# Combine weights of a mixture of experts: spread over the rows by DRAM transfers and multiplied in on GpSimd

**Profiler page.** The page is one execution under the profiler, slowest core; times in us unless marked ns, Lnnn a source line. Parts: engine busy times, 40 slices in busy tenths (PEclk is TensorE's granted clock), DMA queues, the critical chain, the costliest instruction groups (busy, mean ns, idle before and its releaser), DMA issues. The chain is left out here.

```text
span 1243.9 us, 17616 instructions
## 1 busy us (share of the span) xinstructions
PE 1105.5 (89%) x5588; PEld 861.4 (69%) x5588; DVE 874.3 (70%) x2029; ACT 614.6 (49%) x1742; POOL 262.1 (21%) x210
## 2 busy tenths in 40 slices
PE   8789999999699987999999968678988988959895
PEld 3568888888455545777777766567867867848684
DVE  2688796864678756788887467688398497496434
ACT  3235455566367662222222266776575575425334
POOL 1432121200201003111221033433052052060000
PEclk9999999999799997999999989889999999979998
DMA  6000000000400007311100010000000003000001
GB/s 225 1 1 1 1 2 1 1 1 2 115 1 1 1 1 200 101 39 38 39 1 1 1 68 1 1 0 2 1 2 1 1 1 102 3 1 1 1 1 34
DMA packets 38675, 30.90 MB, mean 25 GB/s; under 512 B 19604, under 2 KB 36437, under 8 KB 38327
## 3 DMA queue, kind: packets, MB, share of 16 engines
q1 hardware_dynamic: 38584, 29.77, 8.3%
HBM read 28.72 MB, written 1.05 MB: 24 GB/s over the span
## 5 line engine op out<-in xcount | busy, mean ns | idle before, releaser
L445 ACT ACTIVATE L_prob<-bank,L_nmx 128x128 f32<-128x128 f32 (+1 forms) x256 | 104.9, 417 | 85.7 <-DVE L_nmx L567 85.2
L337 PE MATMUL bank<-wA,L_outT 128*128 128x256 f32 x512 | 134.4, 387 | 0.8 <-DVEq L1892 0.8
L1004 ACT ACTIVATE M_silu<-bank 128x512 f32<-128x512 f32 x52 | 31.1, 597 | 151.2 <-PE bank L969 151.1
L265 PE MATMUL bank<-w_hi,L_xh 128*128 128x512 f32 x192 | 87.2, 454 | 13.1 <-DVE L_xl L507 11.9
L337 PEld LDWEIGHTS bank<-wA,L_outT 128*128 128x128 f32 x512 | 90.8, 195 | 9.1 <-issue 0.9
L564 DVE TENSOR_REDUCE L_mx<-bank 128x1 f32<-128x128 f32 x128 | 37.1, 290 | 84.4 <-PE bank L305 73.4
L314 PE MATMUL bank<-ident,L_prob 128*128 128x128 f32 x384 | 66.2, 283 | 33.2 <-DVE L_prob L574 32.9
L863 DVE TENSOR_REDUCE X_mx<-bank 128x2 f32<-128x512 f32 x128 | 80.3, 683 | 19.5 <-PE bank L793 19.5
L574 DVE TENSOR_SCALAR L_prob<-L_prob,L_rinv 128x128 f32<-128x128 f32 (+1 forms) x256 | 89.2, 391 | 4.6
L482 ACT ACTIVATE L_probT<-bank 128x384 f32<-128x384 f32 x128 | 62.4, 488 | 57.5 <-PE bank L314 55.3
L646 POOL TENSOR_TENSOR L_q_rot<-L_t_cos,L_t_sin 128x512 f32<-128x512 f32 x40 | 51.0, 1275 | 183.3 <-DVEq L545 183.3
(11 more groups left out here) (314 smaller groups left out, 2950.9 us busy)
## 6 DMA issues: line engine op xcount, KB each, us to landing
wA<-in_L_attn_w_qkv SPq DMA_DIRECT2D x4, 1280.0 KB, 13.8
raw_g<-in_L_ffn_wg SPq DMA_DIRECT2D x16, 192.0 KB, 3.8
raw_u<-in_L_ffn_wu SPq DMA_DIRECT2D x16, 192.0 KB, 4.1
raw_d<-in_L_ffn_wd SPq DMA_DIRECT2D x8, 384.0 KB, 4.9
wA<-in_L_ffn_W SPq DMA_DIRECT2D x3, 1024.0 KB, 8.2
wA<-in_L_attn_Wq SPq DMA_DIRECT2D x4, 512.0 KB, 7.3
wA<-in_L_attn_Wo SPq DMA_DIRECT2D x1, 2048.0 KB, 14.4
P_wo_raw<-in_L_attn_w_o SPq DMA_DIRECT2D x1, 2048.0 KB, 7.9
```

Of the source, the lines that this page charges most:

```text
L265: m = pe.matmul(b_proj[u % 2][:, :], x[:, kc, i * P:(i + 1) * P], ww, start=(kc == 0 and z == 0), stop=(kc == KC - 1 and z == 2))
L337: m = pe.matmul(b_y[:, i * C:(i + 1) * C], outT[:, n % 2, i * P:(i + 1) * P], w.wo[:, h, :], start=(h == 0 and i == 0), stop=(h == HQ - 1) ...
L445: m = act.activation(prob[:, n % 3, c0:c1], b_score[n % 2][:, c0:c1], ACT.Exp, bias=nmx[:, n % 4, i:i + 1], scale=scale, accum_out=rsum[:, ...
```

**Old kernel.**

| | before |
|---|---|
| time, median of 3 runs (lowest to highest) | 1244.57 us (1241.15 to 1245.48) |
| span of the profiled execution | 1243.9 us |
| PE busy | 1105.5 us (89%) |
| DVE busy | 874.3 us (70%) |
| ACT busy | 614.6 us (49%) |
| POOL busy | 262.1 us (21%) |
| expert units (first hidden matmul to last low part) | 483.8 to 713.0 us |
| 510 to 660 us: PE, DVE, ACT, POOL busy | 150.0, 131.0, 41.8, 35.5 us |
| 510 to 660 us: granted clock of PE | 1.00 |
| 485 to 505 us: moved by DMA | 308 GB/s |

**Computes.**

```python
scores = jax.nn.sigmoid(x @ gate_w)
topk_w, topk_i = jax.lax.top_k(scores, TOP_K)
topk_w = topk_w / (jnp.sum(topk_w, axis=-1, keepdims=True) + 1e-20)
combine = jnp.sum(jax.nn.one_hot(topk_i, N_EXP, dtype=topk_w.dtype) * topk_w[..., None], axis=1)
g = jnp.einsum('td,edf->tef', x, wg)
u = jnp.einsum('td,edf->tef', x, wu)
act = jax.nn.silu(g) * u
routed = jnp.einsum('tef,efd,te->td', act, wd, combine)
shared = jax.nn.silu(hidden_states @ sg) * (hidden_states @ su) @ sd
return routed + shared
```

**Change tried.** The combine weights are no longer split into bf16 parts. In unit 3 TensorE turns them (eight fp32 transposes, into two banks), ScalarE copies the 32 x 1024 result to SBUF, and SyncE stores it to DRAM. For each chunk SyncE then loads a 128 x 1024 tile in which each row is a copy of the weights of its expert (two broadcast transfers, three tiles in turn, 512 KB a chunk). GpSimd multiplies the product by that tile (`weigh`), between VectorE's product and ScalarE's `high`; the selection matmul and VectorE's second multiply are gone. The routing moves to units 0 and 1, with the top-6 search ahead of the first product. GpSimd's low parts of the weights are issued one tensor per unit after `weigh`, and the weight loads of a group stand in SyncE's queue ahead of the row loads of every third chunk. The tile `sel` and its load are dropped.

```diff
-            for kind in ("p", "g", "u", "w")[0 if n == weighted_from else 1:4 if weighted else 3]:
+            for kind in (before or {}).get(n, ()) + ("g", "u"):
@@ hidden
-        if ("w", n) in self.turn:
-            s, rd = self.turn["w", n]
-            if rd:
-                pe.wait_ge(self.read[s], rd)
-            weights(pe, n, self.bank[s], tok).then_inc(self.filled[s], 1)
@@ high
-        act.wait_ge(self.act_ready, n + 1)
+        if self.weighted(n):
+            act.wait_ge(self.weighed, self.n_weighted(n))
+        else:
+            act.wait_ge(self.multiplied, n + 1)
@@ product
+        if self.weighted(n):
+            to = self.act_f[:, n % 2, :]
+            if self.weighted(n - 2):
+                dve.wait_ge(self.weighed, self.n_weighted(n - 2))
+        else:
+            to = self.act_c[:, n % 3, :]
+            if n >= 3:
+                dve.wait_ge(self.act_lo_ready, n - 2)
+        dve.tensor_tensor(to, self.bank[s][:, :], self.silu[:, n % 2, :], ALU.mult).then_inc(self.multiplied, 1)
+        dve.wait_ge(self.multiplied, n + 1)
+        dve.sem_inc(self.read[s], 1)
+
+    def weigh(self, pool, n, rows):
+
+        pool.wait_ge(self.multiplied, n + 1)
         if n >= 3:
-            dve.wait_ge(self.act_lo_ready, n - 2)
-        if ("w", n) in self.turn:
-            v = self.own.up(dve.tensor_tensor(self.act_f[:, n % 2, :], self.bank[s][:, :], self.silu[:, n % 2, :],
-                                              ALU.mult))
-            dve.wait_ge(self.own.sem, v)
-            dve.sem_inc(self.read[s], 1)
-            s, rd = self.turn["w", n]
-            dve.wait_ge(self.filled[s], rd + 1)
-            dve.tensor_tensor(self.act_c[:, n % 3, :], self.bank[s][:, :], self.act_f[:, n % 2, :], ALU.mult)\
-                .then_inc(self.act_ready, 1)
...
+            pool.wait_ge(self.act_lo_ready, n - 2)
+        pool.tensor_tensor(self.act_c[:, n % 3, :], self.act_f[:, n % 2, :], rows, ALU.mult).then_inc(self.weighed, 1)
@@ row edges of a chunk
+def weight_rows(r):
+
+    edges = sorted({0, P} | {FE * e - P * r for e in range(GCH + 2) if 0 < FE * e - P * r < P})
+    return [((P * r + p0) // FE, p0, p1) for p0, p1 in zip(edges, edges[1:])]
@@ sync
-                for q in range(RAW, NGRP):
-                    sp.wait_ge(lo_ready, q - RAW + 1)
-                    sp.wait_ge(hi_ready, q - RAW + 1)
+                def weights(q):
+                    sp.wait_ge(lo_ready, 3 * (q - RAW + 1))
                     moe_load(sp, A, q, raw, loaded)
+
+                def combine_rows(c):
+
+                    if c == 0:
+                        sp.wait_ge(combT_ready, 2)
+                        sp.dma_start(comb_rows[:, :], combT[:, :]).then_inc(combT_stored, 16)
+                        sp.wait_ge(combT_stored, 16)
+                    if c >= ROWS:
+                        sp.wait_ge(un.weighed, 2 * (c - ROWS + 1))
+                    for e, p0, p1 in weight_rows(c % GCH):
+                        sp.dma_start(row_slots[c % ROWS][p0:p1, :],
+                                     comb_rows[4 * (c // GCH) + e, :].partition_broadcast(p1 - p0))\
+                            .then_inc(rows_loaded[c % ROWS], 16)
+
+                weights(3)
+                weights(4)
+                for c in range(NCH):
+                    if c and c % GCH == 0 and c // GCH + 4 < NGRP:
+                        weights(c // GCH + 4)
+                    combine_rows(c)
@@ tensor
+                def turn_weights():
+                    pe.wait_ge(comb_ready, 1)
+                    for h in range(2):
+                        s, rd = un.turn[f"p{h}", TURN]
+                        pe.wait_ge(un.read[s], rd)
+                        for t in range(4):
+                            m = pe.transpose(bank[s][0:NE, t * P:(t + 1) * P], comb[:, 4 * h + t, :], ident[:, :])
+                        m.then_inc(un.filled[s], 1)
...
-                            pe.wait_ge(lo_ready, q + 1)
+                            pe.wait_ge(lo_ready, 3 * q + 2)
...
+                        if n == TURN:
+                            turn_weights()
+                        un.hidden(pe, n)
@@ scalar
+                    if n == TURN:
+                        for h in range(2):
+                            s, rd = un.turn[f"p{h}", TURN]
+                            act.wait_ge(un.filled[s], rd + 1)
+                            act.activation(combT[:, HT * h:HT * (h + 1)], bank[s][0:NE, :], ACT.Copy)\
+                               .then_inc(combT_ready, 1)
+                            act.wait_ge(combT_ready, h + 1)
+                            act.sem_inc(un.read[s], 1)
@@ vector
-                    for z in range(3):
-                        dve.wait_ge(vown.sem, v)
-                        v = vown.up(dve.tensor_copy(parts[:, :, z, :], comb[:, :, :]))
...
-                routing = [route_scores, route_top, route_weights, lambda: None, route_turned]
+                def route_scores_and_top():
+                    route_scores()
+                    route_top()
+
+                routing = [route_scores_and_top, route_weights]
@@ gpsimd
-                for q in range(NGRP):
+                def split_lo(q, name):
                     pool.wait_ge(hi_ready, q + 1)
+                    pool.tensor_tensor(lo[q % SPLIT][name][:, :, :], raw[q % RAW][name][:, :, :],
+                                       hi[q % SPLIT][name][:, :, :].bitcast(F32), ALU.subtract).then_inc(lo_ready, 1)
+
+                for q in range(SPLIT):
                     for name in "gud":
-                        m = pool.tensor_tensor(lo[q % SPLIT][name][:, :, :], raw[q % RAW][name][:, :, :],
-                                               hi[q % SPLIT][name][:, :, :].bitcast(F32), ALU.subtract)
-                    m.then_inc(lo_ready, 1)
+                        split_lo(q, name)
+                for n in range(2 * NSH, NU):
+                    q, r = place(n // 2)
+                    c = n // 2 - NSH
+                    if n % 2 == 0:
+                        pool.wait_ge(rows_loaded[c % ROWS], 32 * (c // ROWS + 1))
+                    un.weigh(pool, n, row_slots[c % ROWS][:, HT * (n % 2):HT * (n % 2 + 1)])
+                    for p in range(SPLIT, NGRP):
+                        lag = n - (2 * first_chunk(p) - 4)
+                        if 0 <= lag < 3:
+                            split_lo(p, "gud"[lag])
```

More of the change, by code:

```diff
@@ L929, with __init__ @@
     DLAG = 2
-    def __init__(self, sb, sem, n_chunks, weighted_from, bank, xh, xl, w_up, w_down, own, by_half=False):
-        self.bank, self.xh, self.xl, self.w_up, self.w_down, self.own = bank, xh, xl, w_up, w_down, own
+    def __init__(self, sb, sem, n_chunks, weighted_from, bank, xh, xl, w_up, w_down, by_half=False, before=None):
+        self.bank, self.xh, self.xl, self.w_up, self.w_down = bank, xh, xl, w_up, w_down
+        self.weighted = lambda n: weighted_from is not None and n >= weighted_from
+        self.n_weighted = lambda n: n - weighted_from + 1
         self.n_chunks, self.NU = n_chunks, 2 * n_chunks
@@ L937, in __init__ @@
         for n in range(self.NU):
-            weighted = weighted_from is not None and n >= weighted_from
-            for kind in ("p", "g", "u", "w")[0 if n == weighted_from else 1:4 if weighted else 3]:
+            for kind in (before or {}).get(n, ()) + ("g", "u"):
                 self.turn[kind, n] = (k % 4, k // 4)
@@ L950, in __init__ @@
         self.silu_ready = sem("silu_ready")
-        self.act_ready = sem("act_ready")
+        self.multiplied = sem("multiplied")
+        self.weighed = sem("weighed")
         self.act_hi_ready = sem("act_hi_ready")
@@ L956, in __init__, with hidden @@
         self.y_turned = sem("y_turned")
-    def hidden(self, pe, n, weights):
+    def hidden(self, pe, n):
         c, ht = self.unit(n)
@@ L1002, in gate @@
         if n >= 2:
-            act.wait_ge(self.act_ready, n - 1)
+            act.wait_ge(self.multiplied, n - 1)
         act.activation(self.silu[:, n % 2, :], self.bank[s][:, :], ACT.Silu).then_inc(self.silu_ready, 1)
@@ L1024, in product @@
         dve.wait_ge(self.filled[s], rd + 1)
-        if n >= 3:
-            dve.wait_ge(self.act_lo_ready, n - 2)
-        if ("w", n) in self.turn:
-            v = self.own.up(dve.tensor_tensor(self.act_f[:, n % 2, :], self.bank[s][:, :], self.silu[:, n % 2, :],
-                                              ALU.mult))
-            dve.wait_ge(self.own.sem, v)
-            dve.sem_inc(self.read[s], 1)
-            s, rd = self.turn["w", n]
-            dve.wait_ge(self.filled[s], rd + 1)
-            dve.tensor_tensor(self.act_c[:, n % 3, :], self.bank[s][:, :], self.act_f[:, n % 2, :], ALU.mult)\
-                .then_inc(self.act_ready, 1)
[L1036 to L1040, removed]
+        if self.weighted(n):
[11 more added lines that the diff above has]
+        pool.wait_ge(self.multiplied, n + 1)
+        if n >= 3:
+            pool.wait_ge(self.act_lo_ready, n - 2)
```

(54 more changed lines are left out.)

**Estimate beforehand.** The prediction took TensorE to set the expert stage's pace, with VectorE about tying after the change. Its terms, -8.5 (matmuls saved) + 2.7 (start) + 1.3 (late rows, tail) = -4.5 us, gave 1240.0 us, range 1233.5 to 1249.0.

**Outcome.** The edit cost 0.95% of the run time.

| | before | after |
|---|---|---|
| time, median (lowest to highest) | 1243.87 us (1241.15 to 1245.48) | 1254.87 us (1253.36 to 1257.86) |
| ratio to before, 95% interval | | 1.0095 (1.0075 to 1.0115) |
| span of the profiled execution | 1243.9 us | 1253.3 us |
| first to last silu of the expert units | 485.63 to 708.55: 222.9 us | 483.34 to 720.22: 236.9 us |
| TensorE's wait for the low part, whole stage | 3.6 us, 3 times | 19.9 us, 7 times |

The kernel became slower by 11.0 us. In the profiled executions the expert units account for it: they take 14.0 us more from the first silu to the last.

The account below looks back on a forecast made before the run.

Parts of the forecast that it names:

- the price of late rows: Expert stage: rows arriving late behind weight transfers, together with a longer tail, were put at 1.3 us lost.
- The way to slower that was named: Four weight groups issued ahead of row loads each hold the multiply up 4 us more: 16 us, 1256 us; slower 0.16.
- The saving of 0.23 us a unit: Expert units: TensorE loses one of 19 matmuls in 48 units, saving 11.0 us alone, at 4.14 us a unit.
- VectorE held up by GpSimd: VectorE's subtraction starts with GpSimd's multiply, estimated at 1.23 us, and takes 1.23 + 0.47 us.
- VectorE about ties with TensorE: Expert units: VectorE's cycle is 4.1 to 4.3 us with weight casts, so 8.5 of the 11.0 us were counted.
- The start: Top-6 search of 2.6 us ahead of the first product, where TensorE already waits for VectorE: about 2.7 us lost.

**Why the prediction was wrong.**

**Main cause.** The changed kernel took 1254.87 us in place of 1243.87 because of a wait in SyncE's queue. The loads of each of four groups of expert weights wait there for GpSimd's low parts, and the row loads of the next chunk stood behind them: at the first of the four their tile had been free for 18.7 us (513.3 to 532.0 us) when they were issued. Moving the weight loads two chunks back in the queue, with the same bytes, gave 1240.63 us: 14.2 us of loss gone, and the kernel 0.22% (0.13 to 0.31%) faster than before.

**The step that failed: the price of late rows.** The forecast, 1240.0 us with a range up to 1249.0, gave 1.3 us to rows that arrive late behind weight transfers and to a longer tail together. The nine units (a unit is one chunk of 128 hidden rows for 512 tokens) that the late rows disturb lose 19.1 us in the trace of the changed kernel. Of this 13.4 us are TensorE's waits, and an estimated 4.8 us come from matmuls that started 0.43 us apart in place of 0.23 behind three of these waits. With the weight loads moved back the stage from the first silu to the last takes 16.6 us less. I had treated it as a transfer in a busy DMA queue. The transfer was the smaller part, 9.2 us from the issue to GpSimd's multiply: the issue that waited for the low parts held the row loads behind it, SyncE issued nothing from 509.0 to 529.1 us, and the rows could not be issued before that. The order of the waits was readable in the diff, and the time at which each ends could be had from the unit times: GpSimd's last low part comes about four units after the tile is free.

**The way to slower that was named.** The forecast named the place, four weight groups ahead of row loads that hold the multiply up 4 us each, 1256 us, as the strongest way to the other side, with a chance of 0.16 for slower in all. Place and size were about right (16 us there, 19.1 us in the trace), but the 4 us were an assumption: the wait for the low parts, from which they could have been worked out, was not named, and it stayed out of the sum. A cost that follows from the program's order, and not from luck, belongs in the sum.

**The saving of 0.23 us a unit: right.** Undisturbed units went from 4.37 to 4.15 us; 47 of these intervals give 10.5 us.

**VectorE held up by GpSimd: right.** The subtraction takes 1.77 us (median) where it took 0.69, with GpSimd's multiply of 1.29 us beside it. This agrees with the Trainium skill, "SBUF — State Buffer", section "Who interferes with whom": a VectorE instruction with two SBUF inputs contends with a GpSimd instruction that reads SBUF. The product, with one input in PSUM, kept its 0.68 us. As the forecast had it, VectorE about ties with TensorE: with the weight loads moved back in the queue the tie costs 2.9 us, against 2.5 us that I had taken off; in the changed kernel itself little of it shows, 0.5 us outside the disturbed units. It is not what made the kernel slower: with the multiply on VectorE the subtraction was back at 0.69 us and the time still 1252.63 us, and with the multiply on GpSimd and the weight loads moved back it was as slow as before and the time 1240.63 us.

**The start: right in direction, too small.** The top-6 search ahead of the first product was put at 2.7 us; unit 4 comes 4.9 us later than before, counted from the first silu. A part that I missed is again the collision: the router's steps now run beside GpSimd's first low parts. VectorE at the start, first the kernel before, then the kernel after:

```profile
492.11 1.91 DVE L1044 TENSOR_TENSOR M_act_l<-M_act_c,M_act_h 128x512 fp32r<-128x512 f32 x1
493.94 0.41 DVE L1307 TENSOR_TENSOR M_comb<-M_score,M_rest 128x256 f32<-128x256 f32 x1
...
494.84 0.17 DVE L1311 TENSOR_SCALAR M_den<-M_den 128x8 f32<-128x8 f32 x1
...
495.29 0.43 DVE L1315 TENSOR_TENSOR M_comb<-M_comb,M_den 128x256 f32<-128x256 f32 x1
...
488.99 1.45 DVE L1348 TENSOR_TENSOR M_comb<-M_score,M_rest 128x256 f32<-128x256 f32 x1
...
490.92 1.20 DVE L1352 TENSOR_SCALAR M_den<-M_den 128x8 f32<-128x8 f32 x1
...
492.40 1.74 DVE L1356 TENSOR_TENSOR M_comb<-M_comb,M_den 128x256 f32<-128x256 f32 x1
...
494.88 0.69 DVE L1046 TENSOR_TENSOR M_act_l<-M_act_c,M_act_h 128x512 fp32r<-128x512 f32 x1
```

Three router steps take 3.4 us more, and the first subtraction, which stood beside a low part before, 1.2 us less. TensorE's clock has a share too: in 484 to 505 us it was granted at 0.84, before at 1.00. How the 4.9 us divide between these is not shown. With the routing put back in three units on top of the moved weight loads the time fell by 3.4 us (1240.63 to 1237.27 us). With the routing alone put back it was 1253.88 us against 1254.87, within the intervals, though its trace is 4.7 us shorter from the first silu to the last; how much of the start later waits take up stays open.

**What to carry to other kernels.**

A queue that issues transfers is a program of its own: list its waits in order with the time at which each ends, and put no transfer whose target is free behind one whose source is not ready. A new load that has to arrive in every few units should go ahead of a load that may come units later. When an operation is moved to GpSimd to relieve VectorE, look for a two-input SBUF operation of VectorE that starts at the same time, and allow for the whole GpSimd instruction on top of it: here the subtraction went from 0.69 to 1.77 us beside a multiply of 1.29 us.

**What the runs showed of the hardware that I had not expected.**

A wait of TensorE cost more than its own length where the granted clock fell with it. The windows of the kernel after (window, us, then busy time and instructions of PE, PEld, DVE, ACT and POOL, the granted clock, DMA share, GB/s) around the wait of 4.17 us:

```profile
510.00:539.00 29.00, 29.00 (x127) 23.47 (x127) 23.58 (x52) 7.77 (x13) 14.55 (x9) 1.00 0.41 96
...
544.30:547.50 3.20, 3.15 (x8) 2.51 (x9) 3.20 (x11) 0.09 (x1) 0.00 (x0) 0.51 0.00 0
547.50:560.00 12.50, 12.50 (x56) 10.18 (x55) 11.92 (x24) 3.69 (x6) 10.95 (x7) 1.00 0.00 0
```

Behind the wait the clock was granted at half, 1.2 GHz in place of 2.4, and the matmuls started 0.43 us apart in place of 0.23; from 544.35 to 547.46 us seven of them took 3.11 us in place of 1.61, 1.5 us more. The same followed the waits of 5.11 us (0.60 in the stretch behind it) and 3.88 us (0.55), and that of 2.23 us (0.59 in 632.2 to 635.5 us), and did not follow the one of 2.07 us (1.00). By the starts of the matmuls the lower clock behind the waits of 4.17, 3.88 and 2.23 us cost an estimated 1.5 + 1.65 + 1.65 = 4.8 us of the 19.1 us that the late rows cost.
